# Cross step of a decoder layer: c is turned three batches ahead, behind the scores, and rounded a step after it is copied

### What is the reference?

```python
x = _layernorm(x + _L0_attn_ref(x, Wq, Wkv, Wo))
x = _layernorm(x + _L0_xattn_ref(x, ctx_1024, ...))
x = _layernorm(x + _L0_ffn_ref(x, ...))

def _L0_xattn_ref(c, q, w_cq, b_cq, w_c, b_c, w_q, b_q, W_l, b_l):
    cq = einsum('bcd,bqd,d->bcq', c, q, w_cq) + b_cq
    s = (c @ w_c + b_c)[:, :, None] + (q @ w_q + b_q)[:, None, :] + cq
    a = softmax(s, axis=2)
    c2q_att = einsum('bcq,bqd->bcd', a, q)
    b_att = softmax(max(s, axis=2), axis=1)
    q2c_att = einsum('bc,bcd->bd', b_att, c)[:, None, :]
    return concatenate([c, c2q_att, c * c2q_att, c * q2c_att]) @ W_l.T + b_l

def _L0_ffn_ref(x, Wq, routers, leaf_keys, leaf_values, Wout_w, Wout_b):
    gate = sigmoid((x @ Wq.T) @ routers.T)
    leaf_prob = _leaf_probs(gate)          # products of g and 1-g down 8 levels
    return (leaf_prob @ leaf_values) @ Wout_w.T + Wout_b
```

### What was edited?

Turning c moves from its place between the second half of the projection and the gate to the place behind the scores, and from two entries ahead to three. The loop starts one step earlier for it. ACT copies the turned c at the end of its step, where it rounded c before, and rounds it in the next step, where it copied c before. SyncE's part of the program is unchanged.

```diff
-        STEPS = range(-2, L + 3)
+        STEPS = range(-3, L + 3)
...
                 def turn_y2(t):
-                    after(pe, c_copied, t + 2 if live(t + 2) else -1)
+                    after(pe, c_copied, t + 3 if live(t + 3) else -1)
...
                 def turn_c(t):
                     pe.wait_ge(c_in[t % 2], 16 * (t // 2 + 3))
-                    if live(t - 3):
-                        after(pe, y2T_lo_done, t - 3)
+                    if live(t - 4):
+                        after(pe, y2T_lo_done, t - 4)
...
                         project(t, 1)
-                    if t == -2:
-                        turn_c(0)
-                    elif t >= 0 and live(t + 2):
-                        turn_c(t + 2)
                     if live(t - 1):
                         gate(t - 1)
                     if live(t + 1):
                         begin_z(t + 1, 1)
-                    if t < 0:
+                    if -2 <= t < 0:
                         constant_products("c")
                     if live(t + 2):
                         scores(t + 2)
-                    if t == -2:
-                        turn_c(1)
+                    if live(t + 3):
+                        turn_c(t + 3)
                     if live(t - 2):
                         tree_out(t - 2)
...
-                    if live(t + 2) and t != -1:
-                        copy_c(t + 2)
-                    if t == -2:
-                        round_c(0)
-                        copy_c(1)
                     if t == -1:
                         late_out(0)
-                        round_c(1)
+                    if live(t + 2):
+                        round_c(t + 2)
...
                         ins.then_inc(a_done, 1)
-                        if t >= 0:
-                            round_c(t + 2)
+                    if live(t + 3):
+                        copy_c(t + 3)
```

### What did one profiled run look like?

How to read it: one execution, slowest core, us unless ns; L and a number is a source line. 1 busy time by engine, 2 the same in 40 slices (tenths; PEclk the granted TensorE clock), 3 DMA queues, 4 the chain that set the end, 5 groups by cost and what they waited for, 6 DMA issues and landing times. The chain is left out here.

```text
span 1276.5 us, 43839 instructions
## 1 busy us (share of the span) xinstructions
PE 1249.7 (98%) x18812; PEld 1090.5 (85%) x18812; DVE 870.9 (68%) x2075; ACT 572.3 (45%) x1236; POOL 422.4 (33%) x413
## 2 busy tenths in 40 slices
PE   8999999999999999999999999999889999999996
PEld 6888888888888888888888888888779999999995
DVE  5666666666666667666666666667447787878886
ACT  5323332233232232332322323222478888888883
POOL 0021121111021021111112111101247888888885
PEclk9999999999999999999999999999999999999997
DMA  6011211110110101111010110013441111111111
GB/s 206 11 39 29 58 40 40 31 40 23 52 39 23 47 23 40 31 44 39 27 41 19 37 36 25 19 40 119 120 133 61 58 58 59 58 58 59 63 54 42
DMA packets 65301, 65.12 MB, mean 51 GB/s; under 512 B 11700, under 2 KB 58069, under 8 KB 65109
## 3 DMA queue, kind: packets, MB, share of 16 engines
q1 hardware_dynamic: 64821, 61.80, 15.9%
q10 hardware_dynamic: 288, 0.52, 0.1%
HBM read 42.97 MB, written 19.31 MB: 49 GB/s over the span
## 5 line engine op out<-in xcount | busy, mean ns | idle before, releaser
L839 POOL TENSOR_TENSOR prob<-prob,rowinv 128x512 f32<-128x512 f32 x64 | 67.3, 1052 | 514.2 <-DVE rowinv L699 514.2
L390 PE MATMUL proj_ps<-xT_hi,w_hi 128*128 128x512 f32 x512 | 207.6, 406 | 1.2 <-DVE home L671 0.6
L706 DVE STREAM_TRANSPOSE probT<-prob 32x512 f32<-32x512 f32 x256 | 179.9, 703 | 40.2 <-POOL prob L839 37.6
L390 PE MATMUL proj_ps<-xT_hi,w_lo 128*128 128x512 f32 x512 | 200.5, 392 | 0.1
L390 PE MATMUL proj_ps<-xT_lo,w_hi 128*128 128x512 f32 x512 | 199.9, 391 | 0.2 <-DVE xT_lo L740 0.2
L572 ACT ACTIVATE home<-proj_ps 128x512 f32<-128x512 f32 x143 | 84.8, 593 | 176.7 <-PE proj_ps L390 176.7
L475 PE MATMUL o_ps<-wo_hi,vecT_hi 128*128 128x256 f32 x512 | 143.8, 281 | 0.7 <-DVE vecT_lo L775 0.7
L475 PE MATMUL o_ps<-wo_hi,vecT_lo 128*128 128x256 f32 x512 | 143.3, 280 | 0.0
L475 PE MATMUL o_ps<-wo_lo,vecT_hi 128*128 128x256 f32 x512 | 143.0, 279 | 0.0
L593 ACT ACTIVATE prob<-prob 128x512 f32<-128x512 f32 x64 | 40.5, 632 | 210.1 <-DVE prob L690 210.1
L627 ACT ACTIVATE vecT_hi<-vecT_ps 128x1024 fp32r<-128x1024 f32 x64 | 65.7, 1026 | 127.5 <-PE vecT_ps L459 123.1
(11 more groups left out here) (181 smaller groups left out, 3050.9 us busy)
## 6 DMA issues: line engine op xcount, KB each, us to landing
x_res<-in_x_rows_dram SPq DMA_DIRECT2D x64, 128.0 KB, 2.0
y_rows<-y_nat SPq DMA_DIRECT2D x256, 32.0 KB, 1.6
out_dram<-y SPq DMA_DIRECT2D x64, 128.0 KB, 1.8
x_cols<-in_xT_dram SPq DMA_DIRECT2D x15, 512.0 KB, 4.1
c_nat<-y_rows SPq DMA_DIRECT2D x30, 256.0 KB
q_nat<-in_ctx_dram SPq DMA_DIRECT2D x32, 77.0 KB
w<-in_ctx_dram SPq DMA_DIRECT2D x19, 128.0 KB, 2.8
home<-qw_rows SPq DMA_DIRECT2D x1, 1694.0 KB
```

What stands on the lines that cost most here:

```text
L390: ins = pe.matmul(dst[:], w[:, j, k, cols], t[:, k, :], start=(m == 0), stop=(m == 5))
L706: ins = dve.transpose(probT[b * L:(b + 1) * L, :, (b % 2) * L:(b % 2 + 1) * L], prob[b * L:(b + 1) * L, :, :])
L839: pool.tensor_tensor(prob[:], prob[:], rowinv[:].unsqueeze(2).broadcast_to([P, NH, L]), ALU.mult).then_inc(prob_done, 1)
```

### How long did it take before?

| | before |
|---|---|
| time, median of 3 | 1277.42 us |
| the profiled execution's own time | 1278.29 us |
| its span | 1276.5 us |
| PE busy over the span | 1249.7 us (98%) |
| PE waits at L1137 for aT, 960 to 1240 us | 2.7 us |
| PE turns c (L1148), two steps in a row | starts at 1100.39 and 1110.57 us |
| PE in the step between | gate at 1100.74, scores at 1102.69, tree's output at 1103.50 us |

### Faster or slower?

Run time stayed within half a per cent, up by 0.36%.

The kernel after takes 1282.43 us (median of 5 runs, 1277.78 to 1284.38), the kernel before, run beside it, 1277.91 us (5 runs, 1275.54 to 1281.65). The ratio is 1.0036, 95% interval 1.002 to 1.0053: a small loss, within the 0.5% that the prediction called no change, at 4.0 us above its likeliest time and inside its range.

What follows compares the result with a forecast made beforehand. TensorE was taken to bound the cross part, busy for all 30 us of a window. 1277.4 + 0.5 (ramp) + 0.5 (late loads) = 1278.4 us; range 1273.5 to 1288 us, 8 times in 10.

Steps and rivals of the forecast that it cites:

- The steady steps keep their 10.18 us: Cross part: no matmul or copy is removed and TensorE's starts follow without a gap, so each step stays 10.18 us.
- The ramp costs 0.5 us once: Ramp: the copy of entry 1 now stands ahead of the first aT, for which PE already waits: about +0.5 us.
- The copy of c just fits ahead of the turning of y2: Steps: the copy takes the rounding's slot, 1106.11 to 1106.72, before the turning of y2 at 1106.89 needs it.
- The load of c is the strongest way to the slower side: Load issued behind the store at 1100.46, estimated 2.7 us, lands about 1103.2; c is now turned near 1103.1.
- few misses, worth about 0.5 us in all: Steps: the next step's load went out 0.8 us earlier against the turning, so late loads add only about 0.5 us.
- a load that misses in each step (1289 us): Slow case: c's load 0.4 us late in each of some 28 steps, kernel 1289 us.

### Why was the prediction right, and which term was too small?

**Main cause.** The kernel after took 1282.43 us, against 1277.91 before, because PE now waits for c, in the profiled execution in every third step. The change makes PE need each c about 7.5 us earlier in steps of 10.2 us, while its load still stands behind the store in SyncE's queue. The room from the load's issue to its use shrank from 11.0 to 3.5 us in an undisturbed step, and the load needs 2.7 us when it is alone and 3.8 to 4.7 us in the steps in which PE waited. In the profiled execution PE waited 8 times, 4.6 us in all, and the loop took 318.5 us instead of 315.2. The 8 steps were 6.0 us longer than 8 undisturbed ones, more than the waits themselves; shorter undisturbed steps and smaller waits for aT gave part of it back. With the load moved ahead of the store, and nothing else changed, the waits were gone, the loop took 313.5 us and the time was 1277.97 us against 1278.76 before (ratio 0.9993, interval 0.9975 to 1.001), where the change had 1.0036 (1.002 to 1.0053). With the load left behind the store and only the turning 1.4 us later, the waits were gone too, and the ratio was 1.0001. The change repeated beside that run had 1.0019 (1.000 to 1.0038). The loss doesn't come in every execution: of 17 of the kernel after, 9 were 2.6 to 6.3 us longer than the longest of 46 of the kernel before at the same granted clock, and 8 were not longer. Of each kind one was profiled: the 4.6 us of waits belong to one of the 9, and in one of the 8 they were 0.3 us.

**"The steady steps keep their 10.18 us": nearly right.** PE was saturated before, and no matmul was removed. Undisturbed steps became 10.14 us, 0.04 to 0.05 us shorter, over some 30 steps 1.3 us. The likely reason is the order of product kinds. Before, a step changed six times between fp32r products and fp32 work (turnings, scores); with the turning of c between scores and tree it changes four times. With the turning behind the tree's product it is six again, and the step was 10.18 us again. No run separates the number of changes from the turning's place as such, so the reason stays open. The prediction missed this gain, which hides part of the loss.

**"The ramp costs 0.5 us once": right in size, not lasting.** From the first turning of c to the first use of aT by c2q it was 919.86 - 912.52 = 7.34 us before and 923.23 - 915.29 = 7.94 us after, and PE's wait for aT grew from 0.53 to 1.02 us. At the first turning of y2 it was made up (28.3 and 28.2 us after the first turning of c).

**"The copy of c just fits ahead of the turning of y2": right.** No wait of PE for that copy shows in the steady steps, and both kernels that kept the new order on ACT but had c in time were level with the kernel before.

**"The load of c is the strongest way to the slower side": right; "few misses, worth about 0.5 us in all": the term that was mis-sized.** It measured 4.6 us of waits in the profiled execution, and 0.3 us in a milder one. The landing was estimated at 2.7 us from the loads of 128 KB and 512 KB, and that was exact for an undisturbed load. What failed was to take it as constant. In about every third step a packet of about 16 KB of instructions ran on one of the DMA engines at the same time, 0.9 to 1.7 us of that engine's time, and the last rows of c landed 3.3 to 4.2 us after the issue instead of 2.0 to 2.4. All 8 loads that PE waited for had such a packet beside them, none of the other 17 did. The prediction priced only a load that misses in each step (1289 us) and otherwise left 0.5 us; with 0.8 us to spare the load misses in every third step. What was shown by experiment is the late load; that the instruction packet makes it late is read from the traces, as no run moved those packets.

The step that the prediction reckoned with, its load issued at 1100.46, was itself disturbed, and the kernel before shows how: SyncE took 1.75 us to issue the store ahead of that load, and in the next step 0.81 us, as in most.

```profile
1098.24 1.75 SPq L1035 DMA_DIRECT2D out_dram<-y  x2
...
1108.43 0.81 SPq L1035 DMA_DIRECT2D out_dram<-y  x2
```

The prediction saw that the next step's load had more room and put it at 0.8 us (it is 0.9: that load went out at 1109.73, 0.84 us ahead of the turning at 1110.57, the other 0.07 us behind the one at 1100.39). That makes 3.5 us from issue to use, which is what the undisturbed steps of the kernel after measured. So the room was read rightly, and only the spread of the landing was missing. That the time stayed within 0.5% is owed in part to luck: the prediction reckoned neither with executions without the loss nor with shorter steps.

**How steep the edge is.** With c turned three ahead but at its old place, 2.7 us earlier in the step, PE waited in each of the last 25 steps, 38.9 us in all, and the kernel took 1326.32 us.

### What carries over to other kernels?

Work that is pulled forward needs its loads pulled forward with it: list for each consumer the time from the issue of its DMA to its use, and look at what the issue itself waits behind in its queue (here a store that waits for the slowest engine). A median landing isn't enough for that. Ask what the slowest of many loads takes, and leave room for an instruction packet on the same engines, which held one engine for 0.9 to 1.7 us here. Where there is almost no room, the loss differs from one execution to the next: one profile of the same kernel showed 4.6 us of waits, another 0.3 us.

### What did the runs show of the hardware that was not expected?

- One 16 KB packet of the instruction queue held one of the 16 DMA engines for 0.9 to 1.7 us beside the 8 late loads, and a 256 KB load spread over the engines landed its last rows 3.3 to 4.2 us after the issue instead of 2.0 to 2.4, in the case shown with a tail at 9 to 28 GB/s, although all DMA together was busy only 18% of the time.
- With such a packet during an issue on SyncE that issue was longer: 1.3 to 2.3 us for the two halves of a store instead of 0.81 us, in eight steps of one execution. In three of them the load behind it went out too late.
- The span of the kernel before went with the granted clock of the execution, from 1272.6 us at 0.996 to 1283.0 us at 0.986; the loss of the change shows far more clearly at equal clock than in the medians.
- Steps with two changes fewer between fp32r products and fp32 work were 0.04 to 0.05 us shorter, in every undisturbed step of two kernels.
- The three waits of 0.8 to 1.0 us that PE has for aT in the steady part of the kernel before come in the steps in which ACT also scales a part of g_mat ahead of aT (1.51, 1.50 and 1.34 us, at 1002.46, 1054.54 and 1116.82 us), and in no other step, though ACT copies and rounds c in each.
